# Head attention: in the first batch alone, the jobs for the second batch run in later steps

## The chip, the core and the metric

One core of a Trainium2 chip runs the whole program in one launch. The metric is the device time of one execution in microseconds, as the median of several runs.

## The reference

The input x is 16 batches of 256 tokens of width 128; the context is 16 x 1601 rows of width 128. Four layers follow one another, each added to x behind a layer norm:

```python
x = x + _L0_xattn_ref(_layernorm(x), ctx_1024, ids, pointers, ...)   # gathers three rows for a token
x = x + _L0_ffn_ref(_layernorm(x), ...)        # 8 experts, the best two of a token, and a shared one
x = x + _L1_xattn_ref(_layernorm(x), ctx_1024, ctx_1024, ...)        # 16 heads of width 8
x = x + _L1_ffn_ref(_layernorm(x), ...)        # 16 small experts for each of 8 parts of a token
```

The change is in the third layer. For a batch it computes, with 256 queries and 1601 keys in 16 heads:

```python
qh, kh, vh = heads(q @ Wq + bq), heads(k @ Wk + bk), heads(v @ Wv + bv)
attn = softmax(einsum('bhsd,bhtd->bhst', qh, kh) / sqrt(8))
out = einsum('bhst,bhtd->bhsd', attn, vh).reshape(B, S, 128) @ Wo + bo
```

## The kernel before, in words

Each engine has its own list of instructions, written out by Python loops, and semaphores tie the lists together. Head attention (`head_attention`) runs over 16 batches k; `every_round` calls `attend(k, ...)` for TensorE (L2146) and for VectorE (L2431), and `exps` for ScalarE.

A batch is 26 steps (`STEPS`) on TensorE. Step n does `scores` (8 matmuls into two of three PSUM banks, L2108), and two steps later `weigh` multiplies their exponentials by the values (8 matmuls, which the trace shows as 16, L2123). ScalarE takes two exponentials of 128x1024 for a step (L2232). `scores(n)` waits until the exponential that last held its second bank is done, so TensorE is at most about one step ahead of ScalarE.

Beside this, batch k prepares batch k+1 in 18 jobs, one to a step, all through the one PSUM bank `ps_p`, each matmul job on TensorE followed by a VectorE instruction that empties the bank (`job`, L2041 and L2307; each job waits on `s_job_done` for the one before). In their order they are: seven key jobs (0 to 6), the turn (7, a transpose of the normalized x), query (8), the first value job (9), bound (10), count (11), and six value jobs (12 to 17). `JOB_STEPS` says in which step each stands:

```python
FIRST_STEPS = (*range(8), 9, 10, 11, 12, 13)
JOB_STEPS = [{u: n for n, u in enumerate((*FIRST_STEPS, *values))} for values in (range(16, 21), range(20, 25))]
```

Behind the turn, in the step `SPLIT_AT`, VectorE splits the keys into a high and a low part (`split_keys`, k_hi and k_lo, 1601 columns each). In the step `MAXIMA_AT` both engines look whether the scores need a maximum taken off (`maxima`), and VectorE writes `minus_m`. SyncE's queue then moves them into the layout that the scores read (`place`): it waits for `s_split`, issues 12 transfers of keys, then 12 of queries and one of blank rows, waits until all have landed (`s_placed`), and issues four transfers of `minus_m` (`place_minus`, L1973). After them it loads the context of a later batch (`reload`, L1981). TensorE waits for `placed` and `lowered` in step 0 of the next batch, before its first scores.

The first batch differs. The layer ahead of it (the sparse experts) held the memory of the values, so the seven value jobs of batch 0 itself (`first_value`, called at L2164) run in steps 1 to 7 of batch 0, also through `ps_p`; GpSimd fills the tile of the values first (`empty_values`, L2258 to L2260). In step n a value job stands behind the scores, then `weigh`, then the job of batch 1; that job waits for the value job's VectorE half, and the next value job for the job's. `last_down` is the last matmul block of the sparse experts, put behind the first scores. In step 2 VectorE also sets `den_t` once the results of the sparse experts are stored (`units_end`, L2492).

`early(k)` chooses between two tables: 0 for most batches, 1 for the last two.

Of the kernel before, what the change touches and what calls it, by code (L numbers as in the profile page):

```python
# [28 lines left out]
BATCH, SEQ, D = 16, 256, 128  # L29
# [58 lines left out]
def wait(eng, sem, value):  # L88

    if isinstance(value, int) and value <= 0:  # L90
        return
    eng.wait_ge(sem, value)
# [1633 lines left out]
def head_attention(nc, io, x_sb, ident, norms, loads):  # L1726
# [22 lines left out]
    with ExitStack() as ctx:  # L1749
# [64 lines left out]
        last = Over(nc, "A_", home["probs"], 3 * CH * BLOCK * 4)  # L1814
# [50 lines left out]
        NJ = len(JOBS)  # L1865
        NVALUE = len(VALUE_JOBS)

        def jobs_to(p):
            return NJ * p - NVALUE if p else 0

        FIRST_STEPS = (*range(8), 9, 10, 11, 12, 13)
        JOB_STEPS = [{u: n for n, u in enumerate((*FIRST_STEPS, *values))} for values in (range(16, 21), range(20, 25))]
        assert len(JOB_STEPS[0]) == len(JOB_STEPS[1]) == NJ

        XN_AT = 5
        SPLIT_AT = 7
        INVERT_STEPS = [{15: 0, 16: 1, 17: 2, 19: 3}, {10: 0, 12: 1, 13: 2, 14: 3}]
        MAXIMA_AT = 14
        PREPARED = len(FIRST_STEPS)
        FIRST_AT = {-2: (0,), -1: (1,), 0: (2, 3), 1: (4,), 2: (5,), 3: (6,), 31: (7,), 32: (8,), 33: (9,), 34: (10,),  # L1880
                    35: (BEFORE_SCORES,)}
# [6 lines left out]
        FIN_STEPS = [{21: 0, 22: 1, 23: 2, 24: 3}, {16: 0, 17: 1, 18: 2, 19: 3}]  # L1888
        FIN_AFTER = [sum(1 for u in jobs if u < min(fin)) for jobs, fin in zip(JOB_STEPS, FIN_STEPS)]
        ADD_STEP = (25, 20)  # L1890

        def early(k):
            return int(k >= BATCH - 2)

        STATISTICS_AT = 22
        EXPERTS_AT = {4: 0, 5: 1, 6: 2, 22: 3, 23: 4}
# [46 lines left out]
        with nc.Block() as block:  # L1943
# [93 lines left out]
            def _(pe):  # L2037
# [36 lines left out]
                def first_value(n, issued):  # L2074

                    wait(pe, s_value_done, n)
                    job(1, 0, 0, issued, *VALUE_JOBS[n], s_issued=s_value)
# [52 lines left out]
                def finish(b, parity, jobs_before, piece, ps_to=ps_p[:]):  # L2130

                    if piece < 2:
                        pe.wait_ge(s_divided, 2 * b + piece + 1)
                    if piece == 0:
                        pe.wait_ge(s_job_done, jobs_before)
                    qt, half = divmod(piece, 2)
                    for g in (2 * half, 2 * half + 1):
                        for j in range(HG):
                            cols = slice(32 * j, 32 * j + 32)
                            m = T.matmul(ps_to[cols, qt * D:(qt + 1) * D],  # L2140
                                         o_t[:, parity, g, qt * P + 32 * j:qt * P + 32 * j + 32],
                                         wo[:, g, :], start=(g == 0), stop=(g == GROUPS - 1))
                    if piece == 3:
                        m.then_inc(s_fin, 1)

                def attend(k, parity, last, turn):  # L2146
                    first = isinstance(k, int) and k == 0
                    JOB_AT, FIN_AT, ADD_AT = JOB_STEPS[early(k)], FIN_STEPS[early(k)], ADD_STEP[early(k)]
                    for n in range(STEPS):
                        if n == 0:  # L2150
                            pe.wait_ge(s_job_done, jobs_to(k + 1))
                            if first:
                                pe.wait_ge(s_top_read, TOP_READS + 1)
                            placed(pe, parity, turn)
                            lowered(pe, parity, turn)
                            if first:
                                pe.wait_ge(sparse.s_hid, sparse.hids)
                        if first and n == 1:
                            pe.wait_ge(sparse.s_y, NV)
                        scores(k, parity, n)  # L2160
                        if first and n == 0:
                            last_down()
                        if first and 0 < n <= NVALUE:
                            first_value(n - 1, n)  # L2164
                        if first and n >= LAG:
                            wait(pe, s_value_done, min(n - LAG + 1, NVALUE))
                        if n >= LAG:
                            weigh(k, parity, n - LAG)
                        elif not first:
                            weigh(k - 1, 1 - parity, STEPS - LAG + n)  # L2170
                        if n == 0:
                            wait(pe, s_fin_read, k - 1)
                        if n in JOB_AT and not last:
                            if JOB_AT[n] == PREPARED:
                                pe.wait_ge(s_top_read, TOP_READS * (k + 2) + 1)
                            if n == ADD_AT and not first:
                                pe.wait_ge(s_fin_read, k)
                            if first:
                                wait(pe, s_value_done, min(n, NVALUE))
                            job(k + 1, 1 - parity, turn + parity, JOB_AT[n], *JOBS[JOB_AT[n]])  # L2180
                        if n in FIN_AT and not first:
                            if last:
                                pe.wait_ge(experts.s_job_done, experts.before_choice)
                            elif n == min(FIN_AT):
                                pe.wait_ge(s_top_read, TOP_READS * (k + 2) + 1)
                            finish(k - 1, 1 - parity, jobs_to(k + 1) + (0 if last else FIN_AFTER[early(k)]), FIN_AT[n])
                        if last and n in EXPERTS_AT:
                            if EXPERTS_AT[n] == experts.before_choice:
                                pe.wait_ge(s_fin_read, k)
                            pe_experts.prepare(EXPERTS_AT[n])  # L2190
                        if n == MAXIMA_AT and not last:
                            maxima(k + 1, 1 - parity, turn + parity, PREPARED)


# [92 lines left out]
            def _(dve):  # L2287
# [13 lines left out]
                def first_value(n):  # L2301
                    if n == 0:
                        dve.wait_ge(s_values, 1)
                    dve.wait_ge(s_value, n + 1)
                    value(0, VALUE_JOBS[n][1]).then_inc(s_value_done, 1)
# [124 lines left out]

                def attend(k, parity, last, turn):  # L2431
                    first = isinstance(k, int) and k == 0
                    JOB_AT, INVERT_AT, ADD_AT = JOB_STEPS[early(k)], INVERT_STEPS[early(k)], ADD_STEP[early(k)]
                    for n in range(STEPS):
                        if first and 0 < n <= NVALUE:
                            first_value(n - 1)
                        if first and n == LAG:
                            units_end()
                        if n == XN_AT and not last:
                            normalize(k + 1)  # L2440
                        if n in TAKE_AT:
                            if TAKE_AT[n] == 0:
                                take_o(k, parity, 0)
                            elif not first:
                                take_o(k - 1, 1 - parity, 1)
                        if n == ADD_AT and not first:
                            add_to_stream(k - 1)
                        if n in JOB_AT and not last:
                            prepare(k + 1, 1 - parity, turn + parity, JOB_AT[n])
                        if n == SPLIT_AT and not last:  # L2450
                            split_keys(1 - parity, turn + parity, False)
                        if n == MAXIMA_AT and not last:
                            maxima(k + 1, 1 - parity, turn + parity, PREPARED)
                        if n in INVERT_AT and not first:
                            invert(k - 1, INVERT_AT[n])
                        if k % 2 == 0 and 2 <= k // 2 + 1 < TILES // BT and not first:
                            if n == COMBINE_AT:
                                sparse.combine(dve, chain, k // 2 + 1)
                            if n == COMBINED_STATISTICS_AT:
                                norm.statistics(nc, dve, stats_chain, BT * (k // 2 + 1), BT * (k // 2 + 2))  # L2460
                        if k == BATCH - 2 and n == STATISTICS_AT:
                            dve_experts.statistics(0, TILES - 2 * QT)
                        if last:
                            beside(n)
# [134 lines left out]
```

## Time and profile before

| | us |
|---|---|
| median of 3 runs | 1567.89 (1567.3 to 1569.98) |
| profiled execution | 1569.03 |
| its span | 1567.2 |
| TensorE busy | 1406.1 (90%) |
| ScalarE busy | 1271.1 (81%) |
| VectorE busy | 1010.0 (64%) |
| GpSimd busy | 326.2 (21%) |

The span is what the profiler saw of the profiled execution; 1.83 us of its own time lie around it. Head attention goes from the first exponential at 389.71 us of the span to 1171.2 us; the sparse experts are ahead of it and the head experts behind. A busy TensorE is not one at its peak, since its matmuls are pipelined and their ends are modelled; the stage is read from ScalarE's idle time and from what ended it.

### The profile page before, as it was taken

Reading aid. Unit: us, or ns where it says so; the run is one execution under the profiler, and the core shown is the slowest. Engines: PE = TensorE matmul, PEld = TensorE weight load, DVE = VectorE, ACT = ScalarE, POOL = GpSimd, SP = SyncE. Lnnn points to the kernel's source line nnn. Section 1 sums busy time; section 2 is a strip of 40 time slices with the busy share of each in tenths; the row PEclk is TensorE's granted clock in tenths of the full one; section 3 lists DMA queues with packets and bytes.
Section 4 is the critical chain, followed back from the end, with each engine's and each line's share of the span. In section 5 each row is a group of like instructions: output and inputs, shape, how many; then the busy total and the mean of one; then the engine's idle time right before and its main releaser. Section 6 shows DMA issues by size and latency. Waiting matters only on the chain.

```text
span 1567.2 us, 44275 instructions
## 1 busy us (share of the span) xinstructions
PE 1406.1 (90%) x18136; PEld 838.0 (53%) x18136; DVE 1010.0 (64%) x2583; ACT 1271.1 (81%) x1579; POOL 326.2 (21%) x260
## 2 busy tenths in 40 slices
PE   4468989989899999999999999999887999999996
PEld 3357979988545555555554555555442444344443
DVE  7988477676545656656566565666467767677641
ACT  3573435555899999999999999999996878888784
POOL 6401772110500200202002020000001212222222
PEclk9777999999999999999999999999998999999998
DMA  9502122622423534325434244342328787777773
GB/s 321 185 1 85 62 87 70 151 73 71 104 63 81 115 81 96 89 63 117 100 79 102 59 103 100 83 95 47 101 40 120 108 128 107 115 121 120 117 109 51
DMA packets 95212, 153.61 MB, mean 98 GB/s; under 512 B 17696, under 2 KB 59936, under 8 KB 94624
## 3 DMA queue, kind: packets, MB, share of 16 engines
q1 hardware_dynamic: 88864, 136.00, 42.8%
q0 software_dynamic: 6144, 14.76, 3.1%
q8 instruction: 145, 2.38, 0.6%
q14 instruction: 59, 0.48, 0.1%
HBM read 40.31 MB, written 18.35 MB: 37 GB/s over the span
## 4 chain that ended last, share of the span: by engine, by line
PE 42%; ACT 24%; issue 14%; DVE 9%; SPq 1%; DMA 0%; DVEq 0%; POOL 0%; ACTq 0%; POOLq 0%
ACT C_probs L2232 23%; PE C_ps_s L1474 7%; PE C_ps_o L2123 6%; PE C_ps_s L1465 5%; PE C_ps_s L883 4%; PE C_ps_s L870 3%; PE C_ps_s L2108 3%; PE C_ps_o L1490 3%; PE C_ps_s L850 2%; PE C_ps_p L2065 2%; PE C_ps_s L839 2%; DVE D_gated L1668 1%; DVE D_hit L1644 1%; PE C_ps_p L2140 1%; PE C_ps_o L860 1%
## 5 line engine op out<-in xcount | busy, mean ns | idle before, releaser
L2232 ACT ACTIVATE C_probs<-C_ps_s 128x1024 f32<-128x1024 f32 x832 | 767.9, 1096 | 13.2 <-PE C_ps_s L2108 12.2
L2123 PE MATMUL C_ps_o<-C_probs,C_values 128*16 128x256 f32 x6656 | 440.8, 382 | 1.4 <-DVE C_o_t L2400 0.4
L1544 ACT ACTIVATE D_hidden<-C_ps_s,D_b_up 128x1024 f32<-128x1024 f32 x256 | 279.0, 1115 | 68.0 <-PE C_ps_s L1465 67.8
L2108 PE MATMUL C_ps_s<-C_queries,C_keys 32*128 32x256 f32 x3328 | 211.8, 328 | 31.4 <-ACT C_probs L2232 29.9
L2123 PEld LDWEIGHTS C_ps_o<-C_probs,C_values 128*16 128x16 f32 x6656 | 154.3, 96 | 139.8 <-issue 5.3
L2108 PEld LDWEIGHTS C_ps_s<-C_queries,C_keys 32*128 32x128 f32 x3328 | 127.0, 183 | 162.3 <-ACT C_probs L2232 140.7
L2277 POOL TENSOR_TENSOR C_o_t<-C_o_t,C_den_t 128x512 f32<-128x512 f32 x32 | 46.8, 1464 | 674.5 <-DVE C_den_t L2404 674.5
L1465 PE MATMUL C_ps_s<-D_up_in,D_w_up_r 64*128 64x512 f32 x512 | 129.3, 503 | 17.9 <-ACT D_hidden L1544 17.9
L1474 PE MATMUL C_ps_s<-D_hidden,D_w_down 128*32 128x512 f32 x1024 | 142.5, 631 | 1.1 <-ACT D_hidden L1544 0.6
L1668 DVE SCALAR_TENSOR_TENSOR D_gated<-C_ps_s,D_b_down,D_gate 128x1024 f32<-128x1024 f32 x64 | 82.1, 1282 | 85.9 <-PE C_ps_s L1474 85.3
L2404 DVE RECIPROCAL C_den_t<-C_den_t 128x256 f32<-128x256 f32 x64 | 111.2, 1741 | 32.4 <-DVEq L2392 29.0
L1559 POOL TENSOR_TENSOR D_gated<-D_gated,D_gated 128x1024 f32<-128x1024 f32 x32 | 75.8, 2369 | 267.6 <-DVE D_gated L1668 267.6
L1465 PEld LDWEIGHTS C_ps_s<-D_up_in,D_w_up_r 64*128 64x128 f32 x512 | 48.2, 186 | 145.5 <-ACT D_hidden L1544 87.4
L954 ACT ACTIVATE B_hidden<-C_ps_s,B_b_unit 128x256 f32<-128x256 f32 x184 | 72.7, 475 | 50.6 <-PE C_ps_s L870 50.6
L2322 DVE TENSOR_SCALAR C_k_t<-C_ps_p,C_bqk 128x256 f32<-128x256 f32 (+1 forms) x112 | 50.8, 453 | 73.0 <-PE C_ps_p L2058 71.8
L1490 PE MATMUL C_ps_o<-D_wo,D_gated 128*128 128x128 f32 x512 | 89.6, 300 | 4.3 <-POOL D_gated L1559 2.3
L883 PE MATMUL C_ps_s<-B_w_dn,B_hidden 128*128 128x128 f32 x736 | 92.0, 279 | 0.0
L883 PEld LDWEIGHTS C_ps_s<-B_w_dn,B_hidden 128*128 128x128 f32 x736 | 88.6, 196 | 0.1
L1490 PEld LDWEIGHTS C_ps_o<-D_wo,D_gated 128*128 128x128 f32 x512 | 67.9, 193 | 34.5 <-issue 32.0
L976 POOL DMA_INDIRECT B_sorted_rows<-B_rows_n,B_slots x64 | 65.9, 1030 | 92.6 <-DVE B_slots L1074 73.7
L988 POOL DMA_INDIRECT C_gathered<-B_result_rows,B_slots x64 | 61.2, 957 | 96.0 <-DMA B_result_rows<-B_unit_out 58.3
L2295 DVE TENSOR_TENSOR C_values<-C_ps_p,C_bv 128x256 f32<-128x256 f32 (+1 forms) x112 | 42.0, 375 | 55.4 <-PE C_ps_p L2065 53.8
(302 smaller groups left out, 2005.5 us busy)
## 6 DMA issues: line engine op xcount, KB each, us to landing
D_gate<-D_gate_t SPq DMA_DIRECT2D x128, 256.0 KB, 6.7
C_keys<-C_k_hi SPq DMA_DIRECT2D x128, 200.1 KB, 4.3
C_ctx_t<-ctx_t_dram SPq DMA_DIRECT2D x16, 800.5 KB, 4.7
C_keys<-C_k_lo SPq DMA_DIRECT2D x64, 200.1 KB, 4.1
B_sorted_rows<-B_zeros SPq DMA_DIRECT2D x2, 2944.0 KB, 14.5
B_unit_in<-B_sorted_rows SPq DMA_DIRECT2D x46, 128.0 KB, 2.5
B_result_rows<-B_unit_out SPq DMA_DIRECT2D x46, 128.0 KB
C_queries<-C_q_hi SPq DMA_DIRECT2D x128, 32.0 KB, 2.2
```

The source lines that it names most:

```text
L883: m = T.matmul(ps_s[2][:, v % 2, 0, i * D:(i + 1) * D], hidden[:, (v + 2) % 3, c, i * P:(i + 1) * P], w_dn[:, v % 2, c, :], start=(c == 0) ...
L954: A.activation(hidden[:, (v + 2) % 3, c, :], ps_s[v % 2][:, c // 2, c % 2, :], ACT.Gelu, bias=b_unit[:, v % 4, c:c + 1]).then_inc(s_hid, 1)
L1465: m = T.matmul(ps_u[u % 2][:, s, :], w_up_r[rows, s, pair, :], up_in[rows, parity, hp, :], start=True, stop=True)
L1474: m = T.matmul(ps_e[32 * i:32 * i + 32, s, :], w_down[:, v % EG * 4 + i, :], hidden[:, (4 * v + i) % RING, s, :], start=True, stop=True)
L1490: m = T.matmul(ps_o[:, i, :], gated[:, hp % 2, s, i * P:(i + 1) * P], wo[:, hp * 2 + s, :], start=(hp == 0 and s == 0 and i == 0), stop=(h ...
L1544: nc.scalar.activation(hidden[:, u % RING, :, :], ps_u[u % 2][:], ACT.Gelu, bias=b_up[:, u % PAIRS:u % PAIRS + 1]).then_inc(s_hid, 1)
L1559: G.tensor_tensor(to, to, gated1[:], ALU.add).then_inc(s_gated, 1)
L1668: V.scalar_tensor_tensor(to, ps_e[:], b_down[:, v % EG:v % EG + 1], gate[:, v % GRING], ALU.add, ALU.mult).then_inc(s_read, 1)
L2108: m = T.matmul(ps_s[bank(k, 2 * step + j // 2)][:, j % 2, i, :], keys[rows, parity, g, kt * P:(kt + 1) * P], queries[rows, parity, g, :], ...
L2123: m = T.matmul(ps_o[32 * j:32 * j + 2 * DK, g % 2, :], values[:, parity, kt, g * HG + j, :], probs[:, slot(parity, 2 * step + j // 2), j % ...
L2232: nc.scalar.activation(probs[:, slot(parity, n)], ps_s[bank(k, n)][:], ACT.Exp, scale=SCORE_SCALE1).then_inc(s_exp, 1)
L2404: V.reciprocal(den_t[:, g, :], den_t[:, g, :]).then_inc(s_inverted, 1)
```

## The change

A third table is added, for batch 0 alone (`early(0)` is now 2). In it the jobs of batch 1 stand at steps 0, 5 to 16 and 19 to 23, the split at step 11 in place of 7, and the maxima at step 17 in place of 14. The steps that end the batch before (invert, finish, add) are not run in batch 0, and for it their tables are only indexed by `early(k) % 2`. `first_value` takes the number of jobs issued so far from the table. On all engines the first batch issues the same instructions as before.

```diff
-        assert len(JOB_STEPS[0]) == len(JOB_STEPS[1]) == NJ
+        JOB_STEPS.append({u: n for n, u in enumerate((0, *range(5, 17), *range(19, 24)))})
+        assert all(len(steps) == NJ for steps in JOB_STEPS)
...
-        SPLIT_AT = 7
+        SPLIT_STEPS = (7, 7, 11)
...
-        MAXIMA_AT = 14
+        MAXIMA_STEPS = (14, 14, 17)
...
         def early(k):
-            return int(k >= BATCH - 2)
+            return 2 if k == 0 else int(k >= BATCH - 2)
...
                         if first and 0 < n <= NVALUE:
-                            first_value(n - 1, n)
+                            first_value(n - 1, sum(u < n for u in JOB_AT))
...
-                        if n == SPLIT_AT and not last:
+                        if n == SPLIT_STEPS[early(k)] and not last:
                             split_keys(1 - parity, turn + parity, False)
```

TensorE in steps 1 to 3 of the first batch, before (C_ps_s: scores, C_wv: a value job of batch 0, C_wk: a key job of batch 1, C_ps_o: weighing):

```order
L2108 MATMUL C_ps_s<-C_queries,C_keys 128x256 x8
L2065 MATMUL C_ps_p<-C_wv,C_ctx_t 32x128 x8
L2058 MATMUL C_ps_p<-C_ctx_t,C_wk 32x256 x4
L2108 MATMUL C_ps_s<-C_queries,C_keys 128x256 x8
L2065 MATMUL C_ps_p<-C_wv,C_ctx_t 32x128 x8
L2123 MATMUL C_ps_o<-C_probs,C_values 16x256 x8
L2058 MATMUL C_ps_p<-C_ctx_t,C_wk 32x256 x4
```

and with the change (line numbers behind the table are one higher):

```order
L2109 MATMUL C_ps_s<-C_queries,C_keys 128x256 x8
L2066 MATMUL C_ps_p<-C_wv,C_ctx_t 32x128 x8
L2109 MATMUL C_ps_s<-C_queries,C_keys 128x256 x8
L2066 MATMUL C_ps_p<-C_wv,C_ctx_t 32x128 x8
L2124 MATMUL C_ps_o<-C_probs,C_values 16x256 x8
L2109 MATMUL C_ps_s<-C_queries,C_keys 128x256 x8
L2066 MATMUL C_ps_p<-C_wv,C_ctx_t 32x128 x8
L2124 MATMUL C_ps_o<-C_probs,C_values 16x256 x8
```

The key jobs are gone from these steps; scores follow a value job or weighing directly.

TensorE from the turn (C_xn) over the query (C_xt,C_wq) to the next value job, before:

```order
L2046 MATMUL C_ps_p<-ident,C_xn 128x128 x2
L2108 MATMUL C_ps_s<-C_queries,C_keys 128x256 x8
L2123 MATMUL C_ps_o<-C_probs,C_values 16x256 x8
L2108 MATMUL C_ps_s<-C_queries,C_keys 128x256 x8
L2123 MATMUL C_ps_o<-C_probs,C_values 16x256 x8
L2050 MATMUL C_ps_p<-C_xt,C_wq 32x256 x4
L2108 MATMUL C_ps_s<-C_queries,C_keys 128x256 x8
L2123 MATMUL C_ps_o<-C_probs,C_values 16x256 x8
L2065 MATMUL C_ps_p<-C_wv,C_ctx_t 32x128 x8
L2108 MATMUL C_ps_s<-C_queries,C_keys 128x256 x8
```

and with the change:

```order
L2047 MATMUL C_ps_p<-ident,C_xn 128x128 x2
L2109 MATMUL C_ps_s<-C_queries,C_keys 128x256 x8
L2124 MATMUL C_ps_o<-C_probs,C_values 16x256 x8
L2051 MATMUL C_ps_p<-C_xt,C_wq 32x256 x4
L2109 MATMUL C_ps_s<-C_queries,C_keys 128x256 x8
L2124 MATMUL C_ps_o<-C_probs,C_values 16x256 x8
L2066 MATMUL C_ps_p<-C_wv,C_ctx_t 32x128 x8
L2109 MATMUL C_ps_s<-C_queries,C_keys 128x256 x8
```

The step without a job between turn and query is gone: scores and weighing stand once between them, and once between query and value job.

## Rows read from the trace of the kernel before

**Rows 1.** the page's costliest groups: the exponentials (line, engine, shapes, count | busy, mean ns | idle before)
```profile
L2232 ACT ACTIVATE C_probs<-C_ps_s 128x1024 f32<-128x1024 f32 x832 | 767.9, 1096 | 13.2 <-PE C_ps_s L2108 12.2
```

**Rows 2.** timeline of ScalarE, 380 to 470 us (start, us, engine, line, out<-in, count [idle before <-releaser])
```profile
389.71 1.94 ACT L2232 ACTIVATE C_probs<-C_ps_s 128x1024 f32<-128x1024 f32 x2
392.80 1.94 ACT L2232 ACTIVATE C_probs<-C_ps_s 128x1024 f32<-128x1024 f32 x2 [1.16 <-PE C_ps_s L2108]
...
413.00 58.06 ACT L2232 ACTIVATE C_probs<-C_ps_s 128x1024 f32<-128x1024 f32 x63 [0.19 <-PE C_ps_s L2108]
```

**Rows 3.** timeline of TensorE, 380 to 450 us
```profile
393.17 0.64 PE L2065 MATMUL C_ps_p<-C_wv,C_ctx_t 128*32 128x128 f32 x16 [0.40 <-DVE C_k_t L2322]
395.56 0.64 PE L2058 MATMUL C_ps_p<-C_ctx_t,C_wk 128*32 128x256 f32 x8 [1.75 <-DVE C_values L2295]
...
397.35 2.00 PE L2123 MATMUL C_ps_o<-C_probs,C_values 128*16 128x256 f32 x16
...
403.52 0.64 PE L2065 MATMUL C_ps_p<-C_wv,C_ctx_t 128*32 128x128 f32 x16 [0.25 <-DVE C_k_t L2322]
...
404.81 0.64 PE L2058 MATMUL C_ps_p<-C_ctx_t,C_wk 128*32 128x256 f32 x8
...
406.15 0.64 PE L2065 MATMUL C_ps_p<-C_wv,C_ctx_t 128*32 128x128 f32 x16 [0.26 <-DVE C_k_t L2322]
...
428.86 0.51 PE L2108 MATMUL C_ps_s<-C_queries,C_keys 32*128 32x256 f32 x8
429.30 1.06 PE L2123 MATMUL C_ps_o<-C_probs,C_values 128*16 128x256 f32 x16
430.17 0.62 PE L2065 MATMUL C_ps_p<-C_wv,C_ctx_t 128*32 128x128 f32 x16
430.72 0.51 PE L2108 MATMUL C_ps_s<-C_queries,C_keys 32*128 32x256 f32 x8
```

**Rows 4.** timeline of GpSimd, 385 to 450 us
```profile
394.85 0.20 POOL L2260 MEMSET C_values<- 65x128 f32 x1
```

**Rows 5.** stretch, length, busy PE, PEld, DVE, ACT, POOL, then granted clock, DMA share, GB/s
```profile
398.00:400.00 2.00, 2.00 (x23) 0.79 (x14) 1.04 (x2) 0.61 (x1) 2.00 (x1) 0.50 0.04 8
```

**Rows 6.** timeline of VectorE, 380 to 450 us
```profile
398.29 0.91 DVE L2492 MEMSET C_den_t<- 128x1024 f32 x1 [0.16 <-issue]
...
412.56 0.42 DVE L2311 COPY C_xt<-C_ps_p 128x256 f32<-128x256 f32 x1 [0.93 <-PE C_ps_p L2046]
...
414.71 1.89 DVE L2348 SCALAR_TENSOR_TENSOR C_k_lo<-C_k_t,C_ends,C_k_hi 128x1601 fp32r<-128x1601 f32 x1
416.52 0.48 DVE L2313 TENSOR_SCALAR C_q_t<-C_ps_p,C_bqk 128x256 f32<-128x256 f32 x1
```

**Rows 7.** timeline of SyncE's DMA queue, first batch, then three later ones
```profile
416.63 1.13 SPq L1956 DMA_DIRECT2D C_keys<-C_k_hi  x2
...
440.11 2.21 SPq L1973 DMA_DIRECT2D C_queries<-C_minus_m  x4
...
682.01 2.23 SPq L1973 DMA_DIRECT2D C_queries<-C_minus_m  x4
...
896.92 1.14 SPq L1956 DMA_DIRECT2D C_keys<-C_k_hi  x2
...
919.93 2.22 SPq L1973 DMA_DIRECT2D C_queries<-C_minus_m  x4
...
945.03 1.15 SPq L1956 DMA_DIRECT2D C_keys<-C_k_hi  x2
...
970.64 2.23 SPq L1973 DMA_DIRECT2D C_queries<-C_minus_m  x4
```

**Rows 8.** timeline of TensorE, turn and first scores of batches 1 and 6
```profile
412.09 0.44 PE L2046 MATMUL C_ps_p<-ident,C_xn 128*128 128x128 f32 x2
...
445.42 0.51 PE L2108 MATMUL C_ps_s<-C_queries,C_keys 32*128 32x256 f32 x8 [0.43 <-ACT C_probs L2232]
...
685.64 0.51 PE L2108 MATMUL C_ps_s<-C_queries,C_keys 32*128 32x256 f32 x8 [0.35 <-ACT C_probs L2232]
```

More of the change, by code:

```diff
@@ L2147, in attend @@
                     first = isinstance(k, int) and k == 0
-                    JOB_AT, FIN_AT, ADD_AT = JOB_STEPS[early(k)], FIN_STEPS[early(k)], ADD_STEP[early(k)]
+                    JOB_AT, FIN_AT, ADD_AT = JOB_STEPS[early(k)], FIN_STEPS[early(k) % 2], ADD_STEP[early(k) % 2]
                     for n in range(STEPS):
@@ L2185, in attend @@
                                 pe.wait_ge(s_top_read, TOP_READS * (k + 2) + 1)
-                            finish(k - 1, 1 - parity, jobs_to(k + 1) + (0 if last else FIN_AFTER[early(k)]), FIN_AT[n])
+                            finish(k - 1, 1 - parity, jobs_to(k + 1) + (0 if last else FIN_AFTER[early(k) % 2]), FIN_AT[n])
                         if last and n in EXPERTS_AT:
@@ L2190, in attend @@
                             pe_experts.prepare(EXPERTS_AT[n])
-                        if n == MAXIMA_AT and not last:
+                        if n == MAXIMA_STEPS[early(k)] and not last:
                             maxima(k + 1, 1 - parity, turn + parity, PREPARED)
@@ L2432, in attend @@
                     first = isinstance(k, int) and k == 0
-                    JOB_AT, INVERT_AT, ADD_AT = JOB_STEPS[early(k)], INVERT_STEPS[early(k)], ADD_STEP[early(k)]
+                    JOB_AT, INVERT_AT, ADD_AT = JOB_STEPS[early(k)], INVERT_STEPS[early(k) % 2], ADD_STEP[early(k) % 2]
                     for n in range(STEPS):
@@ L2449, in attend @@
                             prepare(k + 1, 1 - parity, turn + parity, JOB_AT[n])
-                        if n == SPLIT_AT and not last:
+                        if n == SPLIT_STEPS[early(k)] and not last:
                             split_keys(1 - parity, turn + parity, False)
-                        if n == MAXIMA_AT and not last:
+                        if n == MAXIMA_STEPS[early(k)] and not last:
                             maxima(k + 1, 1 - parity, turn + parity, PREPARED)
```

## The prediction

> **What bounds the kernel now.** I read the page's groups first, then ScalarE, TensorE, GpSimd, VectorE and the DMA queue of SyncE around the first batch of head attention. The exponentials are the bound of that stage: 832 of them, with 13.2 us of waiting in all [rows 1]. The reader is to see in the timeline of ScalarE that most of this waiting lies at the very start: from 413.00 on 63 exponentials run without a break, 58.06 us / 63 = 0.92 us each, two to a step, so 1.85 us a step [rows 2]. The first stands at 389.71 and the 17th at 413.00. At 0.92 us each the 17th would stand at 389.71 + 16 x 0.92 = 404.4, so the first eight steps lose 8.6 us. Whatever shortens this and is not given back before the last exponential shortens the kernel one for one.
>
> TensorE's rows say why [rows 3]. Each of these steps holds scores, a value job of batch 0, weighing, and a key job of batch 1, and both jobs pass through the one bank ps_p. At 395.56 the key job waits 1.75 us for the first values, and the scores of step 2 stand behind it. VectorE wrote those values late because GpSimd filled their tile until 394.85 + 0.20 = 395.05 [rows 4]. After that wait the granted clock goes to its lower level, 1.2 GHz (0.50), in 398 to 400 [rows 5], and 16 matmuls of weighing take 2.00 us where they later take 1.06 us [rows 3]. Steps 4 to 6 then turn in 406.15 - 403.52 = 2.63 us, as value job, weighing, key job and VectorE's reading follow each other.
>
> The second thing to see is what follows a batch's jobs. SyncE's queue places the keys of batch 1 from 416.63, when VectorE has written k_lo, then the queries, the blank rows, and at 440.11 four transfers of the maxima [rows 6, 7]. The first scores of batch 1, at 445.42 [rows 8], wait for all of them. This chain runs at its own speed: its last issue starts at 440.11 + 3/4 of 2.21 = 441.8, which is 25.2 us after the first. Of the fifteen chains in the loop over batches the shortest goes from 896.92 to 919.93 + 1.67 = 921.6, or 24.7 us, the longest from 945.03 to 970.64 + 1.67 = 972.3, or 27.3 us [rows 7]. For the landing, the tightest batch bounds it: last issue at 682.01 + 1.67 = 683.7 [rows 7], scores at 685.64 [rows 8], so at most 1.9 us; I take that. Before the change the rows land at 441.8 + 1.9 = 443.7, and the slack is only 445.42 - 443.7 = 1.7 us.
>
> **The change part by part.** Counts of instructions do not change, in any batch. Batches 1 to 15 keep their tables; the counter that first_value waits for only follows the new order. What moves is in the first batch: the key jobs 1 to 6 leave steps 1 to 6 for 5 to 10, the turn goes from 7 to 11, query from 9 to 12, maxima from 14 to 17, the last five value jobs from 16-20 to 19-23.
>
> *Front, a gain.* From the rows [rows 3] at full clock: scores 0.44 us (428.86 to 429.30), weighing 0.87, a job behind it 0.55, key job to the next value 1.34 (404.81 to 406.15), and so a value job ahead of weighing 2.63 - 0.87 - 1.34 = 0.42. Step 1 is as before: the value job at 393.17. The scores of step 2 no longer stand behind a key job and start as soon as the third exponential is done, near 393.9, so ScalarE does not wait for them. The value job of step 1 still holds ps_p until GpSimd is done, so that of step 2 starts at 395.56, weighing at 396.0, and the scores of step 3 at 396.9: this leaves 0.9 us of the old waits. Step 4 follows at 398.6 and step 5 at 400.4, paced by ScalarE. Steps 5 to 7 still carry both jobs: scores at 402.7, 405.3, 407.65 (the last value job is short), and the step after at 409.5. The exponential there starts at 410.1; before, 413.00 + 1.85 = 414.85. Gain 4.8 us.
>
> *The turn, a loss.* Before, one step without a job lay between turn and query, and VectorE's split of the keys (from 412.56 to 416.60) was over when the query's result came [rows 6]. Now the query is one step behind the turn. VectorE reads the query at 416.52 - 412.09 = 4.4 us after the turn [rows 6, 8], done at 4.9; the value job of step 13, due 3.6 us after the turn, waits 1.3 us for it, and the scores of step 14 are behind it. Some 1.2 us of it reaches ScalarE. So the first batch would still end 4.8 - 1.2 = 3.6 us sooner, its successor's scores due near 442.0.
>
> *The placing, what takes it back.* The scores of step 11 come at 409.5 + 2 x 1.86 = 413.2, the turn 1.3 us later at 414.55 (before 412.09 [rows 8]), and the first key transfer 416.63 - 412.09 = 4.54 us after it, at 419.1: 2.5 us later than before, although everything around it is earlier. Query, maxima and minus_m are ready long before SyncE comes to them, so the chain is again 25.2 + 1.9 us, and the first scores of batch 1 start at 446.2: TensorE idles 4.2 us for them. Against 445.42 this is +0.8 us; since scores ran a little ahead of ScalarE before (exponential at 413.00 + 36 x 0.92 = 446.1, now 446.2 + 0.51 = 446.7), the loss is **+0.6 us**. The whole gain and the query's 1.2 us vanish in this wait. The shortest chain would make it 0.5 us less, the longest 2.1 more.
>
> *The clock behind the wait.* An idle piece of 1.75 us was enough to be followed by half rate [rows 3, 5]; this one is over twice as long. Nothing in rows shows half rate at a batch's start, so I bound it: nothing if the clock stays, two steps at most. One step at half rate costs about 2.00 - 1.06 = 0.9 us in weighing plus 0.3 us in scores (0.51 us in a row at full rate, by the same ratio half as much again), **1.2 us**; two 2.4. I take one, as in the row at 397.35. The Trainium skill, "TensorE: Matmul & The Clock Gate", section "What's actually happening", says that the low rate is the default and recent activity is what lifts it, which speaks against any change that makes TensorE idle. By that rule the sum is +1.8 us, without it +0.6.
>
> *Covered.* SyncE's reload of the context for batch 2 goes out some 5 us sooner, that for batch 3 some 4 us later, behind the maxima; it is needed a batch later, about 48 us. The values of batch 1 end in step 23, and their first use is two steps into batch 1. Both cost nothing; uncovered, a transfer that comes late would add its own few us there.
>
> Sum: +0.6 + 1.2 = +1.8 us. The profiled execution is 1569.03 us, so 1570.8 by its own measure; it stands 1.1 us above the median of the runs, 1567.89, and the forecast is **1569.7 us**. A measurement of this kernel tells about 0.2%, 3.1 us, from no change, so this is no change.
>
> **The rivals.** *Slower, the clock falls twice.* The idle piece near 394.3 to 395.56 remains in part, and if it still brings the clock down, the weighing and scores of steps 3 and 4 take longer by some 1.7 us (0.9 for a weighing, 0.3 for scores, the rest in the jobs between). The turn, and through the chain batch 1, comes later by as much: +3.5 us, **1571.4**, and this decides once the piece before 395.56 still ends in half rate. For it: GpSimd's end is not moved. Against: the scores of step 2 now run inside that piece, and weighing follows it without a key job. Chance 0.25.
>
> *Slower, a long chain.* With the longest chain, 27.3 us, +1.8 + 2.1 = +3.9, 1571.8. One in fifteen: 0.08.
>
> *The change does not do what it says.* If the early steps stay as slow as now (VectorE's memset of den_t waits for stores before it), the gain halves and the turn is 2.4 us later: +4.2, 1572.1. VectorE came to that memset at 398.29 after an idle 0.16 us only [rows 6], which speaks against it. 0.07.
>
> *Faster.* If batch 1 did not wait for the chain, the 3.6 us would stay: 1564.3. For this the placing would have to run 4 us faster than any row shows. 0.05.
>
> **How the numbers follow.** The forecast has 0.55. Faster 0.05, the same 0.55, slower 0.25 + 0.08 + 0.07 = 0.40. The range goes from 1567.0 (clock stays, shortest chain, a front 1 us better than worked out: 0.6 - 0.5 - 1.0 = -0.9) to 1573.0 (clock falls twice, and two steps at the second place); it leaves out the faster case and the ends of the slower ones.
>
> **What would show it.** Right: 17th to 19th exponentials some 4.8 us sooner; a gap of near 1 us behind step 13; the first key transfer near 419; TensorE idle some 4 us before batch 1's first scores, which stand near 446, with a granted clock under 1.00 right after. Wrong: no wait there, or scores of batch 1 before 444; then chain or landing was misread, and the kernel is faster.

## The result and the profile after

| | before | after |
|---|---|---|
| median of 20 runs each, us | 1565.31 (1561.93 to 1569.98) | 1569.60 (1565.76 to 1572.17) |
| ratio | | 1.0024, 95% from 1.0016 to 1.0032 |
| profiled execution, us | 1569.03 | 1567.19 (span 1565.4) |

The changed kernel is slower by 0.24%, some 3.8 us (1565.31 x 0.0024); the two medians lie 4.3 us apart. That the profiled execution of after is the shorter of the two says nothing: single executions of either kernel lie 6 us and more apart.

The exponentials of after, in the page's groups, wait 15.8 us in all where they waited 13.2 [rows 1]:

```profile
L2233 ACT ACTIVATE C_probs<-C_ps_s 128x1024 f32<-128x1024 f32 x832 | 767.4, 1105 | 15.8 <-PE C_ps_s L2109 15.8
```

ScalarE's timeline of after shows where (compare [rows 2]; a group has consecutive exponentials with no gap that counts between them):

```profile
389.50 1.94 ACT L2233 ACTIVATE C_probs<-C_ps_s 128x1024 f32<-128x1024 f32 x2
392.60 3.77 ACT L2233 ACTIVATE C_probs<-C_ps_s 128x1024 f32<-128x1024 f32 x4 [1.16 <-PE C_ps_s L2109]
397.34 5.69 ACT L2233 ACTIVATE C_probs<-C_ps_s 128x1024 f32<-128x1024 f32 x6 [0.96 <-PE C_ps_s L2109]
403.40 1.94 ACT L2233 ACTIVATE C_probs<-C_ps_s 128x1024 f32<-128x1024 f32 x2 [0.37 <-PE C_ps_s L2109]
406.51 1.94 ACT L2233 ACTIVATE C_probs<-C_ps_s 128x1024 f32<-128x1024 f32 x2 [1.17 <-PE C_ps_s L2109]
408.91 11.15 ACT L2233 ACTIVATE C_probs<-C_ps_s 128x1024 f32<-128x1024 f32 x12 [0.46 <-PE C_ps_s L2109]
421.29 7.44 ACT L2233 ACTIVATE C_probs<-C_ps_s 128x1024 f32<-128x1024 f32 x8 [1.24 <-PE C_ps_s L2109]
428.96 14.77 ACT L2233 ACTIVATE C_probs<-C_ps_s 128x1024 f32<-128x1024 f32 x16 [0.23 <-PE C_ps_s L2109]
447.49 1.94 ACT L2233 ACTIVATE C_probs<-C_ps_s 128x1024 f32<-128x1024 f32 x2 [3.76 <-PE C_ps_s L2109]
450.92 1.94 ACT L2233 ACTIVATE C_probs<-C_ps_s 128x1024 f32<-128x1024 f32 x2 [1.49 <-PE C_ps_s L2109]
453.43 16.81 ACT L2233 ACTIVATE C_probs<-C_ps_s 128x1024 f32<-128x1024 f32 x18 [0.57 <-PE C_ps_s L2109]
```

The reader is to count. The 17th exponential stands at 408.91, which is 19.4 us after the first, where it was 413.00 - 389.71 = 23.3: the front did gain 3.9 us. The groups up to 428.96 hold 52 exponentials, so 447.49 is the first of batch 1, and the gap of 3.76 us ahead of it is new. Two more gaps, 1.49 and 0.57 us, follow it. The 57th exponential stands at 453.43 - 389.50 = 63.9 us. Before, it stood at 449.67 - 389.71 = 60.0, as its row of before shows:

```profile
449.67 1.10 ACT L2232 ACTIVATE C_probs<-C_ps_s 128x1024 f32<-128x1024 f32 x1
```

So a loss of 3.9 us is there some 60 us into the stage, and it is the size of the measured one.

TensorE's timeline of after gives the reasons (compare [rows 3, 8]):

```profile
395.36 0.65 PE L2066 MATMUL C_ps_p<-C_wv,C_ctx_t 128*32 128x128 f32 x16 [1.17 <-DVE C_values L2296]
...
404.10 0.64 PE L2066 MATMUL C_ps_p<-C_wv,C_ctx_t 128*32 128x128 f32 x16 [0.74 <-DVE C_k_t L2323]
...
415.12 0.44 PE L2047 MATMUL C_ps_p<-ident,C_xn 128*128 128x128 f32 x2
...
420.17 0.65 PE L2066 MATMUL C_ps_p<-C_wv,C_ctx_t 128*32 128x128 f32 x16 [1.30 <-DVE C_q_t L2314]
...
441.47 1.06 PE L2124 MATMUL C_ps_o<-C_probs,C_values 128*16 128x256 f32 x16
446.66 0.80 PE L2109 MATMUL C_ps_s<-C_queries,C_keys 32*128 32x256 f32 x8 [4.13 <-DMA C_queries<-C_minus_m]
447.39 1.91 PE L2124 MATMUL C_ps_o<-C_probs,C_values 128*16 128x256 f32 x16
449.07 1.08 PE L2059 MATMUL C_ps_p<-C_ctx_t,C_wk 128*32 128x256 f32 x8
450.08 0.80 PE L2109 MATMUL C_ps_s<-C_queries,C_keys 32*128 32x256 f32 x8
450.81 1.71 PE L2124 MATMUL C_ps_o<-C_probs,C_values 128*16 128x256 f32 x16
452.35 0.61 PE L2059 MATMUL C_ps_p<-C_ctx_t,C_wk 128*32 128x256 f32 x8
```

The first scores of batch 1 waited 4.13 us for the transfer of the maxima, which before ended behind an exponential [rows 8]. From 446.66 on the same instructions take longer: scores 0.80 us for 0.51, weighing 1.91 and 1.71 for 1.06, the key job 1.08 for 0.61. The stretches of after (busy times of PE, PEld, DVE, ACT and POOL, then the granted clock) name the cause, the lower level of 1.2 GHz, to which the clock falls while TensorE is idle (a mean of 0.84 in 444 to 446):

```profile
442.00:444.00 2.00, 0.53 (x12) 0.03 (x4) 0.00 (x0) 1.73 (x2) 0.00 (x0) 1.00 0.13 41
444.00:446.00 2.00, 0.00 (x0) 0.00 (x0) 0.00 (x0) 0.00 (x0) 0.00 (x0) 0.84 0.02 7
446.00:448.00 2.00, 1.34 (x16) 0.85 (x20) 0.00 (x0) 0.51 (x1) 0.00 (x0) 0.50 0.71 219
448.00:450.00 2.00, 2.00 (x23) 0.56 (x12) 0.00 (x0) 1.43 (x2) 0.00 (x0) 0.50 0.48 196
450.00:452.00 2.00, 2.00 (x24) 0.99 (x24) 1.23 (x3) 1.08 (x2) 0.00 (x0) 0.50 0.05 12
452.00:454.00 2.00, 1.96 (x36) 1.03 (x32) 1.36 (x3) 1.43 (x2) 0.00 (x0) 0.95 0.00 0
```

SyncE's queue in after, first transfer of the keys and the maxima (compare [rows 7]):

```profile
419.66 1.13 SPq L1957 DMA_DIRECT2D C_keys<-C_k_hi  x2
...
443.10 2.20 SPq L1974 DMA_DIRECT2D C_queries<-C_minus_m  x4
```

The last issue starts at 443.10 + 3/4 of 2.20 = 444.75, 25.09 us after the first, and the scores come 1.91 us later.

### The profile page after: what moved, and what is told of

The parts are those of the page before. It is cut to its first block, busy times and chain, and to the rows that moved or that the text cites. A ratio compares the mean times of both kernels' runs of the same rounds, so it can differ in the third digit from the quotient of the medians.

```text
span 1565.4 us, 44275 instructions
## 1 busy us (share of the span) xinstructions
PE 1402.2 (90%) x18136; PEld 837.4 (53%) x18136; DVE 1011.0 (65%) x2583; ACT 1270.5 (81%) x1579; POOL 326.4 (21%) x260
## 4 chain that ended last, share of the span: by engine, by line
PE 37%; ACT 25%; issue 17%; DVE 9%; SPq 2%; DMA 1%; POOL 0%; DVEq 0%; ACTq 0%; POOLq 0%
ACT C_probs L2233 24%; PE C_ps_s L1474 6%; PE C_ps_s L1465 5%; PE C_ps_s L883 4%; PE C_ps_o L2124 4%; PE C_ps_s L870 3%; PE C_ps_o L1490 3%; PE C_ps_s L2109 2%; PE C_ps_s L850 2%; PE C_ps_s L839 2%; DVE D_gated L1668 1%; DVE D_hit L1644 1%; PE C_ps_p L2066 1%; SPq L1957 1%; PE C_ps_o L860 1%
## 5 line engine op out<-in xcount | busy, mean ns | idle before, releaser
L2233 ACT ACTIVATE C_probs<-C_ps_s 128x1024 f32<-128x1024 f32 x832 | 767.4, 1105 | 15.8 <-PE C_ps_s L2109 15.8
L988 POOL DMA_INDIRECT C_gathered<-B_result_rows,B_slots x64 | 61.4, 960 | 95.5 <-DMA B_result_rows<-B_unit_out 58.2
```

The source lines that it names most:

```text
L2233: nc.scalar.activation(probs[:, slot(parity, n)], ps_s[bank(k, n)][:], ACT.Exp, scale=SCORE_SCALE1).then_inc(s_exp, 1)
```

## The experiments

The theory: the change gives 3.9 us at the front, but it makes the turn later, and with it the placing chain that batch 1 waits for; the wait eats the gain and adds the half clock behind it. Rivals: the stall for the query (1.24 us on ScalarE) is the loss; or the chain's wait is an effect of something else, and taking it away brings nothing. Kernels of one set ran beside the kernel before; its median was 1565.47 us in the first set, 1566.39 in the second. The expectations speak of the stage, the time from the first exponential to the end of the last: 781.47 us before, 783.66 after.

**late_query** takes the query's stall away: a step without a job stands between turn and query again. Of the table's line, its steps alone are printed, here and below.

```diff
-(0, *range(5, 17), *range(19, 24))
+(0, *range(5, 12), *range(13, 18), *range(20, 25))
-MAXIMA_STEPS = (14, 14, 17)
+MAXIMA_STEPS = (14, 14, 18)
```

> The change, with one step without a job put back between the turn (step 11) and the query (step 13 in place of 12), so everything behind it is one step later. Theory (batch 1 waits for the placing of its keys and queries, a chain that starts with the split behind the turn): TensorE's wait of 1.30 us for the query's VectorE half and ScalarE's gap of 1.24 us behind it vanish, the first key transfer stays at 419.7 us of the span, the first scores of batch 1 stay near 446.7, TensorE waits 1.2 us longer for them, and the time stays some 0.24% (3.8 us) over the kernel before. Rival (the step taken out between turn and query is what costs): 1.2 us better than the change, some 2.6 us over before.

Ratio 1.0040 (1.0027 to 1.0053). ScalarE's timeline, at batch 1:

```profile
427.93 18.52 ACT L2233 ACTIVATE C_probs<-C_ps_s 128x1024 f32<-128x1024 f32 x20 [0.37 <-PE C_ps_s L2109]
451.55 1.94 ACT L2233 ACTIVATE C_probs<-C_ps_s 128x1024 f32<-128x1024 f32 x2 [5.10 <-PE C_ps_s L2109]
454.97 10.55 ACT L2233 ACTIVATE C_probs<-C_ps_s 128x1024 f32<-128x1024 f32 x11 [1.49 <-PE C_ps_s L2109]
```

The stall of 1.24 us is gone, and the wait at batch 1 has grown from 3.76 to 5.10 us. The first exponential of batch 1 stands 451.55 - 393.34 = 58.2 us into the stage, after had 58.0. So a stall ahead of the chain's wait costs nothing, as the prediction had it, and the rival that blames the query falls. The whole time lies above the 0.24% that the theory gave, and further still from the rival's 2.6 us (0.17%).

**busy_wait** keeps the wait and takes away TensorE's idleness: nine matmuls without a use go into `ps_p` ahead of the wait of batch 1.

```diff
+if k == 1:
+    for _ in range(9):
+        T.matmul(ps_p[:, 0:2 * D], ident[:], wo[:, 0:2, :].rearrange("p g d -> p (g d)"),
+                 start=True, stop=True)
 placed(pe, parity, turn)
```

> The change, with nine matmuls of 128x256 on TensorE put ahead of its wait for the placed rows of batch 1; they write the bank of the jobs, which nothing reads then, and fill most of the 4.1 us. Theory (the half clock behind the wait is a cost of its own): the first scores of batch 1 stay near 446.7, the granted clock stays 1.00 behind them, the gaps of 1.49 and 0.57 us in ScalarE's row vanish, and the time is some 2 us better than the change: 1.5 to 2 us (0.1%) over before. Rival (the clock does not matter, the wait alone does): as the change, 3.8 us over before.

Ratio 1.0014 (1.0001 to 1.0027). TensorE's timeline:

```profile
446.26 4.15 PE L2157 MATMUL C_ps_p<-C_wo,ident 128*128 128x256 f32 x18
450.87 0.51 PE L2109 MATMUL C_ps_s<-C_queries,C_keys 32*128 32x256 f32 x8 [0.46 <-issue]
451.31 1.06 PE L2124 MATMUL C_ps_o<-C_probs,C_values 128*16 128x256 f32 x16
```

ScalarE's timeline of the same kernel:

```profile
451.41 14.11 ACT L2237 ACTIVATE C_probs<-C_ps_s 128x1024 f32<-128x1024 f32 x15 [3.88 <-PE C_ps_s L2109]
```

Its transfers of the maxima on SyncE's queue, and one of its stretches (the columns as above):

```profile
447.47 2.21 SPq L1974 DMA_DIRECT2D C_queries<-C_minus_m  x4
...
450.00:452.00 2.00, 1.54 (x26) 0.74 (x29) 0.00 (x0) 0.59 (x1) 0.00 (x0) 1.00 0.57 159
```

The last of these transfers is issued at 447.47 + 3/4 of 2.21 = 449.13, and the scores come 1.74 us later, so they still wait for the chain and not for the added matmuls, which end at 450.41. The first exponential of batch 1 is no earlier (451.41 - 393.45 = 57.96 us), but the clock stays at 1.00, though the DMA share is 0.57 here too; scores and weighing take 0.51 and 1.06 us at once, and no gap follows. The 57th exponential stands at 61.68 us where the first profile of after has 63.93: 2.2 us less. The whole time alone would not tell the two kernels apart, as their intervals overlap. The Trainium skill says on the page "TensorE: Matmul & The Clock Gate", section "What's actually happening", that the low rate is the default and activity is what lifts it; the two kernels agree, 0.50 behind 4.13 us of idleness and 1.00 behind the same wait filled with matmuls.

**pool_queries** shortens the chain: in the first batch GpSimd's queue issues the blank rows and nine of the twelve query transfers, while SyncE's places the keys.

```diff
-place_queries(parity, range(GROUPS))
+place_queries(parity, range(GROUPS) if sums else range(1))
+if not sums:
+    sp.wait_ge(s_placed_pool, 16 * (1 + 3 * (GROUPS - 1)))
+    sp.sem_inc(s_placed[1], 16 * (1 + 3 * (GROUPS - 1)))
...
+G.dma_start(queries[3::4, 1, :, :].rearrange("p g q -> p (g q)").bitcast(F32),
+            blank[:].bitcast(F32)).then_inc(s_placed_pool, 16)
+pool.wait_ge(s_q_split, 2)
+for g in range(1, GROUPS):
+    for product, part in enumerate((q_hi, q_lo, q_hi)):
+        G.dma_start(queries[product::4, 1, g, :].bitcast(F32),
+                    part[32 * g:32 * g + 32, :].bitcast(F32)).then_inc(s_placed_pool, 16)
```

> The change, with ten of the 25 placing transfers of batch 1 (the blank rows, and the queries of groups 1 to 3) issued from GpSimd's queue beside SyncE's keys, so that the chain is shorter by some 8 us; other batches unchanged. Theory: TensorE's wait for the maxima rows falls from 4.1 us to under 0.5, no half clock behind it, batch 1's first exponential near 443.5 in place of 447.5, and the time is some 3.5 us (0.23%) under the kernel before, 7 under the change. Rival (the front gives nothing, or the wait has another cause): within 1 us of the change, 3.8 us over before.

Ratio 1.0001 (0.9987 to 1.0015); run again in the second set as **pool_again**, 0.9994 (0.9976 to 1.0012).

> The short chain on the change again, for its time: its stage was 777.3 us, 4.2 under before, but its median of 12 runs was that of before. Theory: the stage is again 777 to 778 us and over more runs the time is 0.15 to 0.25% under before. Rival: the time is that of before again, and the difference lies outside the stage.

SyncE's queue in pool_queries:

```profile
417.15 1.13 SPq L1958 DMA_DIRECT2D C_keys<-C_k_hi  x2
...
434.81 2.19 SPq L1975 DMA_DIRECT2D C_queries<-C_minus_m  x4
```

TensorE's timeline of the same kernel, the first scores of batch 1:

```profile
440.71 0.51 PE L2113 MATMUL C_ps_s<-C_queries,C_keys 32*128 32x256 f32 x8 [0.43 <-ACT C_probs L2237]
```

The chain is 434.81 + 3/4 of 2.19 - 417.15 = 19.3 us in place of 25.1, and the scores of batch 1 end behind an exponential again. The 57th exponential stands at 58.0 us (58.5 in pool_again, whose front ran at the lower clock), 6.0 us ahead of after, and the stages were 777.25 and 778.88 us. Inside the stage the theory holds: take the chain's wait away, and the gain of the front comes through. The whole time doesn't follow by as much: it lies under that of after, but it is that of the kernel before, as the rival of pool_again had it, where the stage promised 2 to 4 us less.

**late_turn** does the late half of the change alone: key jobs at steps 0 to 6 as before, the turn and all behind it as in after.

```diff
-(0, *range(5, 17), *range(19, 24))
+(*range(7), *range(11, 17), *range(19, 24))
```

> The late half of the change alone: key jobs 0 to 6 in steps 0 to 6 as before, turn, query and the rest in steps 11 to 16 and 19 to 23, split in 11, maxima in 17. Theory: the first eight steps lose 8.6 us as before, the first key transfer comes near 423.6, batch 1's first scores near 450.7 behind a wait of over 4 us, and half clock behind it: some 7 us (0.45%) over before. Rival (the step between turn and query is the cost): 1.2 us over before.

Ratio 1.0041 (1.0023 to 1.0059). ScalarE's timeline:

```profile
451.56 1.94 ACT L2233 ACTIVATE C_probs<-C_ps_s 128x1024 f32<-128x1024 f32 x2 [4.27 <-PE C_ps_s L2109]
454.69 10.42 ACT L2233 ACTIVATE C_probs<-C_ps_s 128x1024 f32<-128x1024 f32 x11 [1.19 <-PE C_ps_s L2109]
```

Without the moved key jobs the wait is there as well, and the 57th exponential stands at 65.5 us, though the front ran at full clock and lost less than was expected (17th exponential at 21.6 us). The loss belongs to the later turn.

**half_way** is the dose: jobs two steps later than before in place of four.

```diff
-(0, *range(5, 17), *range(19, 24))
+(0, *range(3, 10), *range(11, 16), *range(18, 23))
-SPLIT_STEPS = (7, 7, 11)
+SPLIT_STEPS = (7, 7, 9)
-MAXIMA_STEPS = (14, 14, 17)
+MAXIMA_STEPS = (14, 14, 16)
```

> The change with a table half way: key jobs 1 to 6 in steps 3 to 8, turn and split in 9, query in 11, the rest to 15, the last values in 18 to 22, maxima in 16. Theory: the turn comes some 0.6 us later than before (relative to the first exponential), so the chain ends 0.6 us later and batch 1's first scores start some 1 us sooner than before, as the slack was 1.7; TensorE waits some 1.5 us for them. Stage 780 to 781.5 us: the front's gain is held by the chain at less than the slack. Rival (no chain): the front's gain of some 3 us stays, 778.5.

Ratio 1.0009 (0.9990 to 1.0028), stage 781.0 us. ScalarE's timeline:

```profile
444.36 1.94 ACT L2233 ACTIVATE C_probs<-C_ps_s 128x1024 f32<-128x1024 f32 x2 [2.30 <-PE C_ps_s L2109]
447.50 1.94 ACT L2233 ACTIVATE C_probs<-C_ps_s 128x1024 f32<-128x1024 f32 x2 [1.20 <-PE C_ps_s L2109]
```

ScalarE still waits 2.30 us at batch 1, where the first exponential nevertheless stands at 55.9 us, 0.7 ahead of the mean of before. The half clock behind the wait, which was not expected here, makes a loss of it: the 57th stands at 61.2 us, between before (a mean of 60.4) and after (64.3). TensorE waited 2.96 us where 1.5 were expected.

**all_three** joins late_query and pool_queries, and moves the normalization for batch 1 from step 5 to step 9, where GpSimd no longer fills the values (why, below).

```diff
-if n == XN_AT and not last:
+if n == (9 if first else XN_AT) and not last:
```

> The change with three mendings: the short chain (ten placing transfers of batch 1 from GpSimd's queue), the step put back between turn and query, and the normalizing of batch 1 in step 9 in place of 5, where in the change one of its two instructions took 1.47 us beside GpSimd's filling of the values. Read on the stage, from the first exponential to the end of the last: before 781.5 us, the change 783.7, the short chain alone 777.3. Theory: the gaps of 1.24 and some 0.5 us go too, so 775.5 us, 6 under before. Rival (the gaps are filled by the next wait): 777 or more.

Ratio 0.9993 (0.9975 to 1.0010). The stage came to 775.53 us, as expected, and the 57th exponential to 56.0, 4.3 us ahead of the mean of before, yet the whole time can't be told from no change.

**before_pool** puts the edit of pool_queries on the kernel before, where the chain is not waited for.

> The kernel before, with the ten placing transfers of batch 1 from GpSimd's queue and no other edit. Theory (before, the chain has 1.7 us of slack and binds nothing): the stage stays at 781 to 782 us, the time within 0.1% of before. Rival A (the chain binds before as well): the stage falls by over 1 us. Rival B (transfers from GpSimd's queue cost something elsewhere, which would explain why the short chain's stage was 4 us shorter but its time the same as before): the time rises by 2 to 4 us with the stage unchanged.

Ratio 1.0019 (1.0004 to 1.0034); the medians, 1567.72 and 1566.39 us, lie only 1.3 us apart. The stage was 780.36 us, 1.1 us under the first profile of before, and its 57th exponential at 59.4 us. That is no sign of rival A, since this front ran at full clock (17th exponential at 21.9 us, before at 23.3 or later). A longer time without a longer stage is what rival B said. But that these transfers cost something when GpSimd issues them is not shown by it: late_query, which issues none there, is longer as a whole than its stage as well (see what stays open). One profile a kernel doesn't locate the excess: in the 14 profiles of this study the first exponential stands anywhere from 386.3 to 393.9 us, and 390.6 to 396.6 us follow the last one, whatever the kernel.

**The two kernels profiled twice more**, to learn what of their first profiles returns:

> The kernel before, unchanged, profiled a second time. Its first profile has a stage (first exponential to the end of the last) of 781.5 us, with a half clock at the front (a ScalarE gap of 2.32 us at step 3). Theory: the front falls to the lower clock only in some executions; where it does not, the gap there is about 0.7 us and the stage 779.8 to 780.5 us. Rival: the front always falls, the stage is 781.2 to 781.8 again, and the forecast's base was right. Batch 1 has no gap over 1 us in either case.

> As the second look at the kernel before: by the theory a stage near 780 us without a half clock at the front, or 781.5 us with it; by the rival always 781.2 to 781.8.

> The kernel after, unchanged, profiled a second time. Theory: the wait at the start of batch 1 (near 3.8 us on ScalarE) and the half clock behind it (1.5 and 0.6 us) come back every time, since both hang on the placing chain, so the stage is 783.2 to 784.2 us; if the front falls to half clock in this execution, 785 to 786. Rival: the half clock behind the wait is there in some executions alone; the stage is then 781.4 to 782 us.

> As the second look at the kernel after: by the theory 783.2 to 784.2 us, with the wait and the half clock behind it; by the rival 781.4 to 782 us without the half clock.

Of these one execution each is timed: before 1565.50 and 1566.15, after 1567.34 and 1569.74 us.

| from the first exponential, us | before, 3 profiles | after, 3 profiles | mean difference |
|---|---|---|---|
| 17th exponential | 23.29, 23.41, 24.21 | 19.40, 20.46, 19.39 | -3.9 |
| 53rd, the first of batch 1 | 56.25, 56.46, 57.26 | 57.99, 58.99, 58.58 | +1.9 |
| 53rd to 57th | 3.72, 3.72, 3.72 | 5.94, 5.98, 5.33 | +2.0 |
| 57th | 59.97, 60.18, 60.98 | 63.93, 64.97, 63.91 | +3.9 |
| 57th to the end of the stage | 721.50, 719.34, 720.28 | 719.72, 718.42, 719.36 | -1.2 |

(Each exponential by its own start in the trace.) For before my theory fell: its front ran at the lower clock in all three profiles. A stretch of before's second profile:

```profile
400.00:402.00 2.00, 2.00 (x23) 0.85 (x16) 0.94 (x2) 0.05 (x1) 2.00 (x1) 0.50 0.00 0
```

The rival missed too, since the stage was 779.52 us in that profile; the 2 us lie in the last row of the table, in some fifteen batches that the change doesn't touch. So the length of the stage, on which my expectations were written, is known to a microsecond or two only, and the place of the 57th exponential is the sharper measure. For after the theory held in this: wait and half clock stood in all three profiles, with stages of 783.65, 783.39 and 783.26 us. That a front at half clock would make the stage 785 to 786 us missed: the front of after ran at it in the second profile, as ScalarE's 2.51 us there shows:

```profile
395.68 5.68 ACT L2233 ACTIVATE C_probs<-C_ps_s 128x1024 f32<-128x1024 f32 x6 [2.51 <-PE C_ps_s L2109]
```

## Why the prediction was right and where it missed

**The mechanism was right.** The gain at the front is taken back by the placing chain, which starts later, runs at its own speed and holds the first scores of batch 1. The chain was forecast at 25.2 us and is 25.09; the landing at 1.9 and is 1.91; TensorE's idle time at 4.2 us and is 4.13; the query's stall at 1.3 us on TensorE and 1.2 on ScalarE, and is 1.30 and 1.24, hidden as forecast (late_query).

**Two terms of the sum were too small.** It was +0.6 us for the wait and +1.2 for the clock, 1.8 in all; the table shows +1.9 and +2.0, together 3.9.

*The wait, +0.6.* In the first profile of after, the first exponential of batch 1 stands 57.99 us into the stage, the forecast had 446.7 - 389.71 = 56.99. The missing 1.0 us: the first key transfer comes 419.66 - 389.50 = 30.16 us in, forecast 29.39, which is 0.77; the rest is that the scores already run at half clock, 0.83 us from their start to the exponential in place of 0.51, less 0.1 of the chain. Before's own stood 0.1 us sooner than taken (56.25 us, not 446.1 - 389.71 = 56.4). Together that is +1.7 in the first profiles. The late transfer goes back to the front, whose gain I put at 4.8 us at the 19th exponential and which gave 3.9: that one stands at 408.91 + 2 x 0.92 - 389.50 = 21.25 us, forecast 410.1 - 389.71 = 20.39. One visible part is the value job at 404.10, which waits 0.74 us for VectorE's copy of the key job; before, such a wait took 0.25 us [rows 3]. VectorE's timeline of after there:

```profile
401.69 0.42 DVE L2296 TENSOR_TENSOR C_values<-C_ps_p,C_bv 128x256 f32<-128x256 f32 x1 [1.45 <-PE C_ps_p L2066]
402.04 1.53 DVE L180 TENSOR_SCALAR C_xn<-x_sb,C_mean,C_rstd 128x128 f32<-128x128 f32 x2
403.49 0.46 DVE L2323 TENSOR_SCALAR C_k_t<-C_ps_p,C_bqk 128x256 f32<-128x256 f32 x1
```

GpSimd's timeline of after at the same time:

```profile
400.76 2.66 POOL L2259 MEMSET C_values<- 128x3072 f32 x1 [0.15 <-POOL C_keys L2269]
```

The normalization for batch 1, which the change doesn't move in the order but which the faster front brings forward in time, now runs beside GpSimd's filling of the values. Its two instructions take 1.53 us, and end some 0.15 us behind the filling. The key's copy stands behind them. Where the normalization did not meet the filling, in after's second profile and in all_three, the gap ahead of the 15th exponential is 0.70 us in place of 1.17, and all_three's 17th exponential stands at 18.92 us; so this meeting costs some 0.5 us.

*The clock, +1.2.* One step at half rate was forecast, with two as the bound of 2.4. It was there from the first scores on and lasted two steps in two profiles of three: 5.94 - 3.72 = 2.2 us and 5.98 - 3.72 = 2.3, in the third 5.33 - 3.72 = 1.6. busy_wait, with the same wait and no half clock, has its 57th exponential 63.93 - 61.68 = 2.2 us sooner. In all six profiles in which TensorE stood idle ahead of batch 1, for 2.96 us (half_way) to 5.47 us (late_query), half clock followed. The premise taken from the front, that 1.75 us was enough, holds less well: behind the same piece the clock stayed at 1.00 in late_turn and before_pool.

**The time itself, 1569.7 against 1569.6 us, is closer than the working deserves.** The three runs of before that the sum stood on had a median of 1567.89 us, 2.6 above the 1565.31 of twenty; the difference was forecast 2.0 us too small by the ratio, 2.5 by the medians. The two errors cancel, which is luck. In chances: no change by over 0.2% had 0.55, and what came is slower by 0.24%, just over that line, which had 0.40. The upper end of the range, 1573.0, is not what its terms give: 1567.89 + 1.8 + 1.7 + 1.2 = 1572.6.

**The rivals.** The clock falling at the front as well is real, in one profile of after out of three: the 17th exponential then came 1.1 us later, where I had priced 1.7 us (the +3.5 held the +1.8 of the sum as well). It is not what made the kernel slower, as the other two profiles lose 3.5 us without it. The chain was of the usual length in the first two profiles (25.1 and 25.0 us) and 25.7 in the third. That the early steps stay as slow as before is refuted by the first row of the table. The faster rival needed the chain to run 4 us faster: pool_queries did run it 5.8 us faster, by other means, and in the stage the gain then came through.

**What stays open.** Several kernels are longer as a whole than the start of their stage says. By the 57th exponential (before's mean 60.4 us) pool_queries should be 2.4 us faster than before, pool_again 1.9, all_three 4.3 and before_pool 1.0; measured are +0.2 (-2.0 to +2.3), -0.9 (-3.8 to +1.9), -1.1 (-3.9 to +1.6) and +3.0 us (+0.6 to +5.3). late_query, at 63.6 us and with no transfer issued by GpSimd, should be 3.2 us slower and is 6.3 (4.2 to 8.3). Which part outside the stage's start pays was not found, nor whether GpSimd's transfers have to do with it, and no version here is faster than the kernel before by more than its measurement can tell.

## What to carry to other kernels

A gain ahead of a chain of fixed length that the next batch waits for is worth nothing unless the chain starts earlier too: ask what issues its first transfer, and whether the edit moves that later. When the gain turns into an idle TensorE, add the clock behind the idle piece to the price, and count it from the first instruction behind the wait; filling the wait with matmuls showed that part alone. And measure a local edit at a point soon behind it: here the 57th exponential of 832 told 3.9 us to half a microsecond, where the end of the stage carries one or two of its own.

## What the runs showed of the hardware that was not expected

The same code runs its front at either clock level. Before's first steps were at 0.50 in three profiles, while late_turn and before_pool, whose first steps are the same, show no such fall (a ScalarE gap of 0.70 us at step 3 where before has 2.3 to 2.4). After fell there once in three profiles, and of the five other kernels' profiles with its first steps pool_again's alone did. An idle piece of 1.2 to 1.8 us is thus priced by a chance.

An elementwise VectorE instruction of 128x128 that takes 340 ns at the median took 1465 ns beside a GpSimd fill of 128x3072. The normalization's line in after (count, then ns at least, median and at most):

```profile
L180 DVE TENSOR_SCALAR C_xn<-x_sb,C_mean,C_rstd x32: 336/340/1465, 329.3 to 1083.6; 128x128 f32<-128x128 f32 x32
```

In after's second profile, where the normalization came behind that fill, its two took 0.59 us together; in the third profile they took 1.52 us beside it again. In the five of the 14 profiles in which the first of the two starts during that fill it takes 1452 to 1465 ns, in the other nine 336 to 375. The addition at 401.69, which reads PSUM, ran beside the same fill in its usual 0.42 us. The Trainium skill's page "SBUF — State Buffer", section "SBUF: two separate sides", says that some VectorE operations and GpSimd share a port pair that is held for a whole instruction, the other one waiting; the trace agrees, since the normalization ends as the fill does.
